# Attention of the fourth layer rebuilt: two heads in the two row halves of TensorE, plain fp32 scores, probabilities as the stationary side

### Which function is being tuned?

```python
def _L3_attn_ref(query, Wq, Wk, Wv, Wp, bp):
    scale = 1.0 / jnp.sqrt(jnp.asarray(E, query.dtype))     # E = 64
    q = jnp.einsum('bnd,hde->bhne', query, Wq) * scale
    k = jnp.einsum('bmd,hde->bhme', query, Wk)
    v = jnp.einsum('bmd,hde->bhme', query, Wv)
    logits = jnp.einsum('bhne,bhme->bhnm', q, k)
    attn = jax.nn.softmax(logits, axis=-1)
    out = jnp.einsum('bhnm,bhme->bnhe', attn, v)
    out = jnp.swapaxes(out, -1, -2).reshape(B, N, E * H)
    return jnp.dot(out, Wp) + bp
...
x = _layernorm(x + _L3_attn_ref(x, L3_attn_Wq, ...), axis=-1)
```

### What does the change do?

The stage is replaced by a new one. A pair of heads lies in the two halves of the partitions (0 to 63 and 64 to 127). A unit is a pair with 512 of its queries, and a unit has 8 slots, one for each 128 keys: 16 pairs, 32 units, 256 slots. In a slot TensorE makes one plain fp32 score product for each head (64 rows, 512 queries) and one fp32r product that adds a bias row, picked by a row of ones. Then it makes the value products of an earlier slot: the stationary side is a block of 128 x 128 probabilities, and the moving side 64 values and a column of ones, 65 columns, 8 products to a slot. The maxima come from fp32r products for both heads, 2 to a slot, and are brought to a row by a 32 x 32 transpose on VectorE and 8 small DMAs. Outputs are divided on VectorE, turned by TensorE for each pair, and projected once for all heads of a batch. The sums of probabilities on GpSimd and the head-wise projection are gone. The diff is cut ("..."); the stage was called as a loop before, and is written out in full after.

```diff
+class PairPlan:
+    def __init__(self, pairs_a_batch, shared_kv):
+        self.per_batch = pairs_a_batch
+        self.n_pairs = BATCH * pairs_a_batch
+        self.n_units = 2 * self.n_pairs
+        self.n_slots = QB * self.n_units
+        self.shared_kv = shared_kv
+        at = {}
+        for n in range(self.n_pairs):
+            first = 2 * QB * n
+            at.setdefault(first - 17, []).append(("q", n))
+            if not shared_kv or n % pairs_a_batch == 0:
+                at.setdefault(first - 15, []).append(("k", n))
+                at.setdefault(first - 10, []).append(("v", n))
+            for u in (2 * n, 2 * n + 1):
+                for m in range(QB):
+                    at.setdefault(QB * u + m - 11, []).insert(0, ("max", u, m))
+            at.setdefault(first + 22, []).append(("turn", n))
+            if n % pairs_a_batch == pairs_a_batch - 1:
+                at.setdefault(first + 24, []).append(("rows", n // pairs_a_batch))
+        self.slots = range(min(at), max(at) + 1)
+        self.uses, self.number = {}, {}
+        for s in self.slots:
+            self.uses[s] = at.get(s, [])
+            for use in self.uses[s]:
+                self.number[use] = len(self.number)
...
+def pair_attention_stage(nc, per, name, pairs_a_batch, shared_kv, w_q, w_k, w_v, w_o, scale, x_init):
+    D = 64
+    D1 = D + 1
+    RING = 12
+    plan = PairPlan(pairs_a_batch, shared_kv)
+    n_units = plan.n_units
+    v_heads = 1 if shared_kv else 2
+    HEADS = 2 * pairs_a_batch
+    with Stage(nc, name) as st:
+        wq = st.sb("wq", [C, HEADS * D])
+        wk = st.sb("wk", [C, (2 if shared_kv else HEADS) * D])
+        wv = st.sb("wv", [C, (1 if shared_kv else HEADS) * D])
+        wo = st.sb("wo", [P, pairs_a_batch, C])
+        q_cols = [st.sb(f"q_cols{k}", [P, SEQ]) for k in range(2)]
+        k_cols = [st.sb(f"k_cols{k}", [P, SEQ]) for k in range(2)]
+        q_round = [st.sb(f"q_round{k}", [P, SEQ], F32R) for k in range(2)]
+        k_round = [st.sb(f"k_round{k}", [P, SEQ], F32R) for k in range(2)]
+        v_rows = [st.sb(f"v_rows{k}", [P, QB, v_heads, D1]) for k in range(2)]
+        probs = st.sb("probs", [P, RING, 2, HALF])
+        o_rows = [st.sb(f"o_rows{k}", [P, QB, 2, D]) for k in range(2)]
+        o_cols = st.sb("o_cols", [P, pairs_a_batch, SEQ])
+        pick = st.sb("pick", [P, P], F32R)
+        bias = [st.sb(f"bias{k}", [P, HALF], F32R) for k in range(2)]
+        part_max = st.sb("part_max", [P, 2, 4, 2])
+        neg_max = st.sb("neg_max", [P, 32], F32R)
+        max_turned = [st.sb(f"max_turned{k}", [P, 32]) for k in range(2)]
+        recip = st.sb("recip", [P, 2, 4])
+        scores = st.ps("scores", [P, 3, HALF])
+        outs = st.ps("outs", [P, HALF])
+        work = st.ps("work", [P, 2, 2, HALF])
...
+            for u in range(n_units):
+                sp.wait_ge(turned, u + 1)
+                if u >= 2:
+                    sp.wait_ge(scores_ready, 2 * QB * (u - 1))
+                for c in range(8):
+                    a, q = divmod(c, 4)
+                    row = bias[u % 2][a * D:a * D + 1, q * P:(q + 1) * P].bitcast(F32)
+                    sp.dma_start(row, max_turned[u % 2][c:P:32, :]).then_inc(bias_in[u % 2], 16)
...
+            for n in range(plan.n_pairs):
+                if n >= 2:
+                    pool.wait_ge(work_filled, plan.number["max", 2 * n - 3, QB - 1] + 1)
+                copied(pool, "q", n)
+                nc.gpsimd.tensor_copy(q_round[n % 2][:, :], q_cols[n % 2][:, :]).then_inc(q_rounded, 1)
+                kv = plan.kv(n)
+                if plan.kv_first(n) == n:
+                    copied(pool, "k", n)
+                    nc.gpsimd.tensor_copy(k_round[kv % 2][:, :], k_cols[kv % 2][:, :]).then_inc(k_rounded, 1)
+        @block.tensor
+        def _(pe):
+            def use(what):
+                n = plan.number[what]
+                to = work[:, n % 2, :, :]
+                drained(pe, n)
+                kind, i = what[0], what[1]
+                if kind in ("q", "k"):
+                    b, p = divmod(i, pairs_a_batch)
+                    w = wq[:, 2 * p * D:2 * (p + 1) * D] if kind == "q" else (
+                        wk[:, :] if shared_kv else wk[:, 2 * p * D:2 * (p + 1) * D])
+                    for h in range(2):
+                        last = nc.tensor.matmul(to[:, h, :], w, per.x_cols[:, b * SEQ + h * HALF:b * SEQ + (h + 1) * HALF],
+                                                start=True, stop=True)
+                elif kind == "v":
+                    b, p = divmod(i, pairs_a_batch)
+                    wide = v_heads * D
+                    w = wv[:, :] if shared_kv else wv[:, p * wide:(p + 1) * wide]
+                    flat = to.rearrange("p h c -> p (h c)")
+                    for t in range(QB):
+                        last = nc.tensor.matmul(flat[:, t * wide:(t + 1) * wide],
+                                                per.x_cols[:, b * SEQ + t * P:b * SEQ + (t + 1) * P], w,
+                                                start=True, stop=True)
+                elif kind == "max":
+                    pair, half = divmod(i, 2)
+                    q, h = divmod(what[2], 2)
+                    if what[2] == 0:
+                        pe.wait_ge(q_rounded, pair + 1)
+                        pe.wait_ge(k_rounded, plan.kv(pair) + 1)
+                    qr, kr = q_round[pair % 2], k_round[plan.kv(pair) % 2]
+                    tile = half * HALF + q * P
+                    for a in range(2):
+                        at = slice(a * D, (a + 1) * D)
+                        last = nc.tensor.matmul(to[:, a, :], qr[at, tile:tile + P], kr[at, h * HALF:(h + 1) * HALF],
+                                                start=True, stop=True)
+                elif kind == "turn":
+                    pe.wait_ge(outs_saved, 4 * (i + 1))
+                    flat = to.rearrange("p h c -> p (h c)")
+                    for t in range(QB):
+                        last = nc.tensor.transpose(flat[:, t * P:(t + 1) * P],
+                                                   o_rows[i % 2][:, t, :, :].rearrange("p a e -> p (a e)"), per.ident[:, :])
+                else:
+                    pe.wait_ge(wo_in, 32)
+                    for p in range(pairs_a_batch):
+                        copied(pe, "turn", pairs_a_batch * i + p)
+                    flat = to.rearrange("p h c -> p (h c)")
+                    for t in range(QB):
+                        for p in range(pairs_a_batch):
+                            last = nc.tensor.matmul(flat[:, t * C:(t + 1) * C], o_cols[:, p, t * P:(t + 1) * P], wo[:, p, :],
+                                                    start=p == 0, stop=p == pairs_a_batch - 1)
+                last.then_inc(work_filled, 1)
+            def slot_scores(s):
+                u, k = divmod(s, QB)
+                pair, half = divmod(u, 2)
+                qc, kc = q_cols[pair % 2], k_cols[plan.kv(pair) % 2]
+                if k == 0:
+                    pe.wait_ge(bias_in[u % 2], 128 * (u // 2 + 1))
+                if s >= 1:
+                    pe.wait_ge(exp_done, 2 * s - 1)
+                for a in range(2):
+                    at = slice(a * D, (a + 1) * D)
+                    nc.tensor.matmul(scores[:, (2 * s + a) % 3, :], kc[at, k * P:(k + 1) * P],
+                                     qc[at, half * HALF:(half + 1) * HALF], start=True, stop=False)
+                for a in range(2):
+                    at = slice(a * D, (a + 1) * D)
+                    nc.tensor.matmul(scores[:, (2 * s + a) % 3, :], pick[at, :], bias[u % 2][at, :],
+                                     start=False, stop=True).then_inc(scores_ready, 1)
+            def values(g):
+                u, rest = divmod(g, QB)
+                a, j = divmod(rest, 4)
+                pair = u // 2
+                vr = v_rows[plan.kv(pair) % 2]
+                pe.wait_ge(exp_done, 2 * (QB * u + 2 * j + 1) + a + 1)
+                if j == 0:
+                    pe.wait_ge(outs_saved, 2 * u + a)
+                    copied(pe, "v", plan.kv_first(pair))
+                for k in (2 * j, 2 * j + 1):
+                    for q in range(4):
+                        last = nc.tensor.matmul(outs[:, q * D1:(q + 1) * D1],
+                                                probs[:, (QB * u + k) % RING, a, q * P:(q + 1) * P],
+                                                vr[:, k, a if v_heads == 2 else 0, :],
+                                                start=(k, q) == (0, 0), stop=k == QB - 1, skip_group_check=True)
+                last.then_inc(outs_done, 1)
...
+            for s in plan.slots:
+                for what in plan.uses[s]:
+                    use(what)
+                if 0 <= s < plan.n_slots:
+                    slot_scores(s)
+                if 0 <= s - 5 < plan.n_slots:
+                    values(s - 5)
...
+            for s in plan.slots:
+                if 0 <= s < plan.n_slots:
```

(192 more changed lines are left out.)

### Where does the old version spend its time?

How to read it: one execution, slowest core, us unless ns; L and a number is a source line. 1 busy time by engine, 2 the same in 40 slices (tenths; PEclk the granted TensorE clock), 3 DMA queues, 4 the chain that set the end, 5 groups by cost and what they waited for, 6 DMA issues and landing times. The chain is left out here.

```text
span 3587.1 us, 48335 instructions
## 1 busy us (share of the span) xinstructions
PE 3118.0 (87%) x14997; PEld 1764.4 (49%) x14997; DVE 1824.6 (51%) x4001; ACT 1239.1 (35%) x1974; POOL 1104.5 (31%) x686
## 2 busy tenths in 40 slices
PE   5999999999758997462899994969999999999797
PEld 3344444444336665361455553855555555555444
DVE  4455555555426654323565645555666666666311
ACT  1233333333206664120333431314444444444331
POOL 2000000000014443223466661015555555555400
PEclk6576666666657768695899996979999999999898
DMA  4000000000031001271000000000000000000100
GB/s 133 18 24 18 19 22 18 18 24 18 7 105 40 27 24 40 64 216 46 4 1 2 2 1 15 23 13 3 2 2 1 2 1 2 1 2 1 34 0 12
DMA packets 83610, 90.11 MB, mean 25 GB/s; under 512 B 21069, under 2 KB 64407, under 8 KB 83527
## 3 DMA queue, kind: packets, MB, share of 16 engines
q1 hardware_dynamic: 67478, 66.83, 6.3%
q0 software_dynamic: 4528, 10.70, 1.1%
q10 hardware_dynamic: 11520, 11.54, 1.0%
HBM read 63.22 MB, written 25.17 MB: 25 GB/s over the span
## 5 line engine op out<-in xcount | busy, mean ns | idle before, releaser
L960 DVE TENSOR_REDUCE L_attn_part_max<-L_attn_work 128x1 f32<-128x512 f32 x1280 | 874.0, 691 | 490.9 <-PE L_attn_work L721 486.2
L906 ACT ACTIVATE L_attn_probs<-L_attn_scores 128x1024 f32<-128x1024 f32 x640 | 655.2, 1024 | 1217.5 <-PE L_attn_scores L741 621.0
L680 POOL TENSOR_TENSOR L_attn_prob_sum<-L_attn_prob_sum,L_attn_probs 128x1024 f32<-128x1024 f32 x288 | 683.7, 2374 | 267.2 <-ACT L_attn_probs L906 263.1
L738 PE MATMUL L_attn_scores<-L_attn_queries,L_attn_keys 128*128 128x512 f32 (+1 forms) x1280 | 657.1, 527 | 8.4 <-DMA L_attn_queries_b<-L_attn_max_rows 5.8
L758 PE MATMUL L_attn_outs<-L_attn_probs,L_attn_values 128*32 128x256 f32 (+1 forms) x3584 | 639.2, 564 | 0.0
L738 PEld LDWEIGHTS L_attn_scores<-L_attn_queries,L_attn_keys 128*128 128x128 f32 (+1 forms) x1280 | 263.9, 213 | 259.6 <-issue 165.9
L721 PE MATMUL L_attn_work<-L_attn_keys,L_attn_queries 128*128 128x512 f32 x768 | 347.1, 455 | 39.4 <-DVE L_attn_queries L954 26.7
L205 POOL MEMSET L_norm_power<- 128x16 f32 x8 | 0.9, 114 | 1187.6 <-POOLq L80 1175.7
L721 PE MATMUL L_attn_work<-L_attn_keys_m,L_attn_queries_m 64*128 64x512 f32 x512 | 339.8, 669 | 16.1 <-DVE L_attn_queries L998 10.2
L741 PE MATMUL L_attn_scores<-L_attn_queries_b,L_attn_keys_b 65*128 65x512 f32 x768 | 306.8, 399 | 0.0
L721 PEld LDWEIGHTS L_attn_work<-L_attn_keys,L_attn_queries 128*128 128x128 f32 x768 | 147.4, 192 | 292.4 <-DVE L_attn_part_max L960 202.0
(11 more groups left out here) (284 smaller groups left out, 3747.7 us busy)
## 6 DMA issues: line engine op xcount, KB each, us to landing
L_attn_keys<-L_stack_k SPq DMA_DIRECT2D x64, 128.0 KB, 2.4
L_attn_queries<-L_stack_q SPq DMA_DIRECT2D x64, 128.0 KB, 2.5
L_experts_up<-L_ffn_routed_gate_w SPq DMA_DIRECT2D x48, 128.0 KB, 2.2
L_experts_up<-L_ffn_routed_up_w SPq DMA_DIRECT2D x48, 128.0 KB, 2.4
L_experts_down<-L_ffn_routed_down_w SPq DMA_DIRECT2D x48, 128.0 KB, 2.5
L_stack_q<-L_qkv_qh SPq DMA_DIRECT2D x16, 256.0 KB, 5.1
L_stack_q<-L_qkv_ql ACTq DMA_DIRECT2D x16, 256.0 KB, 5.1
L_attn_keys_m<-L_stack_k SPq DMA_DIRECT2D x32, 128.0 KB, 2.4
```

The source lines that it names most:

```text
L680: nc.gpsimd.tensor_tensor(prob_sum[b][:, :], probs[:, 0, :] if k == 1 else prob_sum[b][:, :], probs[:, k, :], ALU.add).then_inc(probs_adde ...
L738: last = nc.tensor.matmul(scores[:, bank, cols], keys[b][:, k * P:(k + 1) * P], queries[b][:, cols], start=True, stop=small)
L906: nc.scalar.activation(probs[:, k, :], scores[:, k % 2, :], ACT.Exp, scale=scale).then_inc(exp_done, 1)
L960: nc.vector.tensor_reduce(part_max[:, k // 2, k % 2:k % 2 + 1], work[:, bank, :], AX.X, ALU.max).then_inc(work_drained, 1)
```

### How long did it take before?

| what | before |
|---|---|
| time, median of 3 | 3582.82 us |
| span of the profiled execution | 3587.1 us |
| PE busy | 3118.0 us (87%) |
| PEld (weight loads, they overlap PE) busy | 1764.4 us (49%) |
| DVE / ACT / POOL busy | 1824.6 / 1239.1 / 1104.5 us |
| first matmul of the fourth layer's attention at | 2387.83 us |
| first 100 us slice after its start at full clock | 2500 to 2600 us, PE 97.68 us busy |

### What was expected?

TensorE was taken to bound the stage; 3.2 us of products, 0.6 of projections and turning and 0.15 of form changes gave slots of 3.95 to 4.0 us, 70 us more, plus 15 for filling and draining: 3670 us, 3590 to 3860.

### What happened to the run time?

The edit cost 2.6% of the run time.

With the new stage the kernel takes 3669.61 us (median of 4 runs, 3665.51 to 3674.69), against 3582.38 us before (4 runs, 3570.38 to 3587.52). That is slower by 87 us. The ratio worked out from the runs is 1.026, with a 95% interval of 1.0235 to 1.0285 (the two medians alone give 1.024). Seven later runs of the kernel before, taken beside the experiments, gave a median of 3574.4 us (3569.95 to 3595.11). The profiled executions lie 76.9 us apart, 3664.0 against 3587.1 us.

The account below looks back on a forecast made before the run.

Parts of the forecast that it names:

- TensorE as what bounds the stage: Stage before the change: TensorE busy 97.76 of 100 us at full granted clock; VectorE, ScalarE and GpSimd below 63.
- the new value products at 1.83 us for eight: Value products of a slot: eight priced like value projections at 1.83 us, against about 1.01 us in the old form.
- the sign: Whole kernel: slower was given a chance of 0.87, faster 0.11, and within 0.2% 0.02.
- the two row halves to run together: Score stage: if halves overlap, two fp32 score products cost about 0.9 us, the bias pair 0.23 us.
- The prediction's upward tail: Stage: row halves not overlapping add 0.5 to 1.4 us a slot; half-height products causing granted clock 0.66 add hundreds of us.
- a pair of maxima at 0.23 us: Maxima products of a slot: the pair costs 0.23 us if the two row halves run together.
- Projections, turn and last projection at 0.6 us a slot: TensorE work besides scores, maxima and values: about 0.6 us a slot, estimated from fp32 products of 0.30 and 0.9 us.
- The changes between forms, at 0.15 us: TensorE switching between product forms within a slot: about 0.15 us a slot.
- The slot at 3.95 to 4.0 us: One of 256 new slots: 3.95 to 4.0 us, 0.27 more than 3.71, or 70 us in all.
- filling and draining: Ends of the longer pipeline in the new stage: some 15 us added.
- The forecast of 3670 us: Whole kernel after the change: 3670 us, range 3590 to 3860.
- The rival on the score form: Score products of the new stage: a rival, named with the experiments, that plain fp32 scores are what costs; no chance given.

### Why was the prediction right?

**The main cause.** The kernel became 87 us slower because of the form of the value products: the probabilities are now their stationary side, in blocks of 128 x 128, where 64 values were it before, two products side by side in the column halves. For 128 keys and 512 queries of two heads (one of 256 such slots) they take 1.93 us of TensorE, which bounds the stage before and after, and took 1.01 us. With the old form alone put back in the new stage (denominators left out), the kernel took 3439.14 us instead of 3669.61 us, and went below the 3582.38 us of before. That is 230 us for 256 slots, or 0.90 us each.

**What the change gave back.** The rest of the new slot is cheaper than its share before, so only 79 of the 236 us (256 times 0.92) are left in the trace. The timeline of TensorE before, which gives the old terms:

```profile
2801.26 0.40 PE L721 MATMUL L_attn_work<-L_attn_keys,L_attn_queries 128*128 128x512 f32 x1
2801.49 0.40 PE L738 MATMUL L_attn_scores<-L_attn_queries,L_attn_keys 128*128 128x512 f32 x1
2801.74 0.40 PE L741 MATMUL L_attn_scores<-L_attn_queries_b,L_attn_keys_b 65*128 65x512 f32 x1
2801.97 0.97 PE L721 MATMUL L_attn_work<-L_attn_keys,L_attn_queries 128*128 128x512 f32 x2
2802.87 1.08 PE L758 MATMUL L_attn_outs<-L_attn_probs,L_attn_values 128*64 128x512 f32 x4
2803.88 0.50 PE L738 MATMUL L_attn_scores<-L_attn_queries,L_attn_keys 128*128 128x512 f32 x1
2804.22 0.40 PE L741 MATMUL L_attn_scores<-L_attn_queries_b,L_attn_keys_b 65*128 65x512 f32 x1
...
2811.51 1.02 PE L695 MATMUL L_attn_work<-x_cols,L_attn_w_qk 128*128 128x512 f32 x2
2812.46 1.08 PE L758 MATMUL L_attn_outs<-L_attn_probs,L_attn_values 128*64 128x512 f32 x4
```

| share of one slot, us by starts | before | after |
|---|---|---|
| value products | 1.01 (2802.87 to 2803.88) | 1.93 |
| scores with bias | 0.96 (two heads, 2 x (0.25 + 0.23)) | 1.18 |
| maxima | 0.46 (two products of 0.23) | 0.34 |
| head-wise projection with denominators / last projection and turn | 0.45 (one of 0.30 + 0.15) | 0.18 |
| projections of q, k and v | 0.47 | 0.36 |
| sum | 3.35 | 3.99 |
| measured slot | 3.71 | 3.98 |

The last two rows of terms are worked out from the two traces: after, 14.49 us of last projection for 128 slots and about 1.1 us for the turn of a pair of 16 slots; (1.91 + 1.91 + 1.98) us for 16 slots of projections; before, two projections of 0.95 us (2811.51 to 2812.46) and 1.83 us of value projections for 8; the head-wise projection took 0.30 us and its denominators 0.15 us for 128 queries.

The two columns do not hold the same things. A change from one form to the next costs time in both kernels: the first product behind value products took 0.34 us before (2803.88 to 2804.22), where others took 0.23 to 0.25, and the one ahead of them 0.32 us (3351.49 to 3351.81). The terms before leave these 0.20 us out, and they are part of the gap of 0.36 us to the measured slot. The terms after have them inside, in the maxima and in the scores with bias. What the new stage won besides its terms is therefore small: TensorE's busy share rose from 97.76 to 99.08 us in 100.

**Step by step.** The prediction took TensorE as what bounds the stage, with VectorE, ScalarE and GpSimd off the path: right. The granted clock is 1.00 in the middle of the stage before and after. Freeing VectorE and GpSimd could win no more than the 2.24 us in 100 in which TensorE was not busy.

It put the new value products at 1.83 us for eight, taken from the value projections of the same form: measured 1.93 us. This term carries the sign, and the row it was taken from was of the same stationary size and almost the same moving size. A price by the 65 moved columns alone (4 passes at 0.43 ns a column, 0.11 us a product, 0.9 us for eight) would have said that the form is even with the old one. With 33 columns instead of 65 the eight products took 1.90 us and the kernel 3661.14 us, so columns moved are not what they cost. At a granted clock of 1.00 a record starts every 0.112 us with 33 and with 65 columns, and the last projection with 128 took 0.113 us a record. The Trainium skill, "TensorE: Matmul & The Clock Gate", section "LDWEIGHTS (loading the stationary operand)", has the load go by its columns; by its formula 128 of them take about 107 ns, an estimate, and the 0.112 us of these traces lies 5% above it. The same page, Part 3, says that a load overlaps with running products only when their row groups differ, though a few lines before it also names a background weight buffer. The runs here don't agree with the first: these products all use the full height, and 32 columns less left the pace of a record at 0.112 us, so their movement was hidden behind the loads.

It took the two row halves to run together, at 0.9 us for the two score products and 0.23 for the bias: measured 1.18 us for both, which is these terms and a small change of form. With both heads in one half the kernel took 3941.89 us and a slot 4.53 us instead of 3.45, which prices the overlap at 1.08 us a slot. The prediction's upward tail (halves one behind the other, or a low granted clock as in the small heads of the first layer) did not come about.

It put a pair of maxima at 0.23 us: measured 0.34 us, because the pair comes first behind the value products. A full-height product in that place also took 0.34 us before (2803.88 to 2804.22). With one rounded pass for the scores, a pair of half-height products behind another such pair took 0.23 us (2822.22 to 2822.45), as the prediction had it.

Projections, turn and last projection at 0.6 us a slot: measured 0.54. The changes between forms, at 0.15 us, were the term that was too small: the value products, maxima and scores with bias together take 3.45 us where the prediction's prices for them give 3.19, so the changes are worth about 0.26 us. The two errors, 0.11 and 0.06 us, cancel in part.

The slot at 3.95 to 4.0 us: measured 3.98. 256 times 0.27 us is 69 us, and the stage grew by 79.2 us, so about 10 us are left for filling and draining, which were put at 15 without a source. The forecast of 3670 us meets the measured 3669.61 us closer than its terms deserve: the mechanism was right, the exact hit is luck.

**The rival on the score form.** One rounded pass instead of plain fp32 (low parts left out) gave 3525.7 us, 0.63 us less in a slot. So plain fp32 is dear, but the two rounded products for each head that it replaced cost nearly as much: scores with bias of both heads took 1.13 us before and take 1.29 us now, in slots without maxima. The score form adds 0.16 us a slot, about a sixth of what the value form adds.

**What stays open.** A stage with the old value form, the new pairs and denominators made in another way was not built. The kernel before made its denominators on TensorE with 0.15 us for 128 queries of a head (2805.23 to 2805.38, behind sums on GpSimd); at that price they would add about 38 us for 256 slots to the 3439 us, an estimate, and the kernel would still be faster than before. Nor was the old value form run without its column halves. In the trace before, the records of its two products start 0.007 us apart, and two full-width fp32 products of 512 columns took 1.91 us (2843.77 to 2845.68 after the change). One behind the other, the two old products would take about that, an estimate, and be no cheaper than the new form's 1.93 us. By these numbers, what the change gave up is less the stationary side as such than two products at once in the column halves.

### What carries over to other kernels?

Price a TensorE product by both its sides: a stationary block of 128 fp32 columns cost 0.112 us a record (0.22 us a product) here, with 33, 65 or 128 columns moved. Where one side has 64 columns and the other is long, make the short side the stationary one and lay two products side by side in the column halves. The Trainium skill, "TensorEngine Tiling (Array Packing)", section "When to Use Tiling", gives this as the swap of stationary and streaming sides with column tiling where the moving side is 64 or less; the runs here agree, 1.01 us against 1.93 us (with 64 values and a column of ones moved). The column halves are part of the advice: by the estimate above the swap alone would win next to nothing.

Count a column that rides along by what it replaces on the engine that bounds the stage. The column of ones cost nothing that the runs show (32 columns less won 0.03 us a slot), and it replaced 0.15 us a slot of denominator products on TensorE. The 513 us of GpSimd work that went with it (1104.5 to 591.5 us busy) were off the path. Price the changes between forms too: here 0.09 us ahead of a group of value products and 0.11 us behind it, before and after.

### What did the runs show of the hardware?

- With a load of 128 fp32 columns and a granted clock of 1.00, a record started every 0.112 us with 33 and with 65 moving columns, and the 128 records of the last projection, with 128 moving columns, took 14.49 us (0.113 us each).
- Two products in the two row halves overlap almost fully: scores with bias of both heads took 1.18 us, and 2.27 us with both heads in one half. A pair of fp32r products of 512 columns in the two halves took 0.23 us, as one of full height does.
- The first product behind a group of value products took 0.34 us instead of 0.23 us, both as one of full height (before) and as a pair of half height (after).
- Two fp32 products of 512 moving and 64 stationary columns, side by side in the column halves, took 1.01 us; two of full width took 1.91 us.
